# Second half's gate, up and down in the next layer's order, stack regions that change roles, and one pool of eight PSUM banks

## The edit

The second half's gate and up pieces 6 to 11 (kinds g, i, j) go from the end of a layer to the next layer's order, ahead of w. The two stack regions, the weights and the hidden activations are laid out in one region of 75776 bytes in which they swap ends from layer to layer, and with that the conditions for gate and up, for their second steps and for the stacking transfers change. All eight PSUM banks form one pool, from which each event takes adjacent banks. `probs` has four slots in sliding layers. The plan's durations and likings are new, and one branch on the weights' second part replaces eight.

```diff
-RING = 3
 SUPERS = 2 * GROUPS
 LAYERS = 2 * B
-USES_RING = "QPATBOLG"
+BANKS = 8
+SWITCH = 0.1
...
-               [("W", 0, p) for p in halves] + [("W", 1, p) for p in halves if final],
+               [("W", h, p) for h in range(1 + final) for p in halves],
                [("Z", r) for r in self.lns], [("L", r) for r in self.lns],
-               [("G", k) for k in range(12)], [("I", k) for k in range(12)], [("J", k) for k in range(12)],
+               [("G", k) for k in self.tail], [("I", k) for k in self.tail], [("J", k) for k in self.tail],
...
+            out += [[(kind, k) for k in range(6, 12)] for kind in "gij"]
...
+            queries = i in (0, 1, 3)
+            return [parts] + pads + (read if queries else [(("g", 11), 0)] if p else [])
...
-            older = [(("V",) + self.key_tiles[n - 2], 0)] if n >= 2 else []
+            m = n - self.slots
+            older = [(("V",) + self.key_tiles[m], 0)] if m >= 0 else [] if self.opening or n >= self.slots // 2 else [(("j", 11), 1)]
...
+                "Z": [("ACT", 0.21, 0.05), ("DVE", 1.6, 0.1)],
+                "L": [("PE", 0.9, 0.2), ("ACT", 1.02, 0.05), ("DVE", 1.22, 0.15)],
+                "G": [("PE", 1.82, 0.2), ("ACT", 0.6, 0.05)], "I": [("DVE", 0.7, 0.1)],
+                "J": [("ACT", 0.62, 0.1), ("POOL", 1.29, 0.1)], "x": [("POOL", 5.5, 0.1)],
...
-            after = {1: ("w", 1, 1), 2: ("Y", 0, 1), 3: ("Y", 1, 1), 4: ("W", 0, 1) if self.causal else ("X", 1),
-                     5: ("X", 3)}[r]
-            older = self.lns[self.lns.index(r) - 1] if r != self.lns[0] else None
-            return [[(after, 1 if after[0] in "wW" else 0)], [(("L", older), 0)] if older else []][step]
+            after = {0: [], 1: [(("w", 1, 1), 1)], 2: [(("Y", 0, 1), 0)], 3: [(("Y", 1, 1), 0)]}[r]
+            if self.causal and r == 1:
+                after = []
+            return [after, [(("L", r - 1), 0)] if r > self.lns[0] else []][step]
         if kind == "L":
             r = e[1]
-            read = [(("P", c), 0) for c in range(self.chunks)]
-            read = {1: [], 2: [(("Q", 1, 0), 0)] + read, 3: [(("Q", 1, 1), 0)] + read,
-                    4: [(("G", 5), 0)], 5: [(("G", 11), 0)]}[r]
+            read = {0: [], 1: [(("g", 11), 0)], 2: [(("Q", 1, 0), 0)], 3: [(("Q", 1, 1), 0)]}[r]
+            if r >= 2:
+                read = read + [(("P", c), 0) for c in range(self.chunks)]
             return [[(("Z", r), 1)] + read, [], []][step]
...
-        if kind == "G":
+        if kind in "Gg":
             k = e[1]
-            gate = [(("I", k - 2), 0)] if k >= 2 else [(("V", 7, self.keys[1][-2]), 0)]
-            return [[(("L", 2 + k // 6), 2), (last_b, 0), (("F", "gu", 1), 0)], gate][step]
-        if kind == "I":
-            return [(("G", e[1]), 1)] + ([(("J", e[1] - 2), 1)] if e[1] >= 2 else [])
-        if kind == "J":
-            return [[(("I", e[1]), 0), (last_b, 0)], []][step]
+            older, own = ("I", "i")[kind == "g"], kind == "G"
+            turned = [(("L", 2 + k // 6), 2), (("F", "gu", 1), 0)] if own else []
+            if k >= 2 and (own or k >= 8):
+                gate = [((older, k - 2), 0)]
+            else:
+                gate = [(("S", 1, 1, 5), 0)] if own else []
+            return [turned, gate][step]
+        if kind in "Ii":
+            k, own = e[1], kind == "I"
+            return [((("g", "G")[own], k), 1)] + ([((("j", "J")[own], k - 2), 1)] if k >= (2 if own else 8) else [])
+        if kind in "Jj":
...
+            before = [(last_b, 0)] if k in (4, 5) else [(("W", 0, 1), 0)] if k >= 6 and own else []
+            return [[((("i", "I")[own], k), 0)] + before, []][step]
...
-            return {"wp": [(("S", 1, 0, 5), 0)], "gu": [(("B", 6 + e[-1], 1), 0)] if e[1] == "gu" else [],
+            return {"wp": [(("S", 1, 0, 5), 0)], "gu": [(("B", 5, len(self.b_units[1]) - 1), 0)],
...
+        def choice(e, start):
+            at = [released(bank) for bank in range(BANKS)]
+            width = self.banks_of(e)
+            fits = {n: max(at[n:n + width] + [start]) for n in range(BANKS + 1 - width)
+                    if None not in at[n:n + width]}
+            if not fits:
+                return None, None
+            begin = min(fits.values())
+            def idle(n):
+                return 0 <= n < BANKS and at[n] is not None and at[n] <= fits_at
+            best = None
+            for n, fits_at in fits.items():
+                if fits_at <= begin + 1e-9:
+                    beside = idle(n - 1) + idle(n + width)
+                    if best is None or beside < best[0]:
+                        best = beside, n
+            return begin, tuple(range(best[1], best[1] + width))
...
+                    if steps[step][0] == "PE" and (kind == "V") != quarters:
+                        key += like["turn"]
...
-        ring = ctx.enter_context(nc.psum_tensor("ring", [P, RING, 2, 512], F32))
-        opsum = ctx.enter_context(nc.psum_tensor("opsum", [P, 2, 512], F32))
+        ring = ctx.enter_context(nc.psum_tensor("ring", [P, BANKS, 512], F32))
...
-        r_z = region(73728)
-        q_st = [at(f"q_st{p}", r_z + 34816 * p, [MAX_ROWS, 2, 8, HALF], BF16) for p in range(2)]
-        k_st = [at(f"k_st{p}", r_z + 34816 * p + 16384, [MAX_ROWS, 8, KPAD], BF16) for p in range(2)]
-        w_gu_sb = at("w_gu_sb", r_z, [P, 2, 2, 2 * HIDDEN], F32R)
-        h_hi = [at(f"h_hi{h}", r_z + 24576 + 24576 * h, [P, M_HID, HALF], F32R) for h in range(2)]
-        h_lo = [at(f"h_lo{h}", r_z + 36864 + 24576 * h, [P, M_HID, HALF], F32R) for h in range(2)]
+        r_z = region(75776)
+        k_st = [at(f"k_st{p}", r_z + 57344 * p, [MAX_ROWS, 8, KPAD], BF16) for p in range(2)]
+        q_st = [[at(f"q_st{p}{n}", r_z + (18432 + 8192 * n if p == 0 else 49152 - 8192 * n), [MAX_ROWS, 8, HALF], BF16)
+                 for n in range(2)] for p in range(2)]
+        w_gu_sb = [at(f"w_gu_sb{i}", r_z + 51200 * i, [P, 2, 2, 2 * HIDDEN], F32R) for i in range(2)]
+        h_at = [[r_z + (24576 + 4096 * m if i == 0 else 47104 - 4096 * m) for m in range(M_HID)] for i in range(2)]
+        h_hi = [[at(f"h_hi{i}{m}", h_at[i][m], [P, HALF], F32R) for m in range(M_HID)] for i in range(2)]
+        h_lo = [[at(f"h_lo{i}{m}", h_at[i][m] + 2048, [P, HALF], F32R) for m in range(M_HID)] for i in range(2)]
...
-        probs = at("probs", r_p, [P, 2, HG, HALF], F32)
-        gate = at("gate", r_p, [P, 2, HALF], F32)
-        hid = at("hid", r_p + 4096, [P, 2, HALF], F32)
+        probs = [at("probs_causal", r_p, [P, 2, HG, HALF], F32), at("probs_sliding", r_p, [P, 4, HG, HALF // 2], F32)]
+        gate = [at("gate0", r_p + 16384, [P, 2, HALF], F32), at("gate1", r_p, [P, 2, HALF], F32)]
+        hid = [at("hid0", r_xt + 18432 + 4096, [P, 2, HALF], F32), at("hid1", r_p + 4096, [P, 2, HALF], F32)]
...
+                        if kind == "G" and k < 2:
+                            for p in range(2):
+                                act.wait_ge(stack_in[p][1], 192 * (a + 1))
+                        elif kind == "g" and k < M_HID + 2:
+                            act.wait_ge(pv_done, V_BASE[a])
+                        act.activation(gate[buffers][:, k % 2, :], pair_of(a, e)[:, 0, :], ACT.Silu,
...
+                        if h:
+                            act.wait_ge(down_ready, 4 * b + 2)
                         else:
-                            act.wait_ge(pv_done, V_BASE[a + 1] - 1)
-                        act.activation(gate[:, k % 2, :], ring[:, slot_of(a, e), 0, :], ACT.Silu,
-                                       scale=DEQUANT).then_inc(gate_done, 1)
-                    elif kind == "J":
-                        h, m = divmod(e[1], M_HID)
-                        act.wait_ge(hid_done, 12 * a + e[1] + 1)
-                        act.activation(h_hi[h][:, m, :], hid[:, e[1] % 2, :], ACT.Copy).then_inc(h_hi_done, 1)
+                            act.wait_ge(b_ready, B_BASE[a] + plan.b_base[6 if m < 4 else SUPERS])
+                        act.activation(h_hi[b % 2][m][:], hid[buffers][:, e[1] % 2, :], ACT.Copy).then_inc(h_hi_done, 1)
...
-                if opens and sg >= 2:
-                    pe.wait_ge(o_copied, SUPERS * a + sg - 1)
-                elif opens and a:
-                    pe.wait_ge(down_res, 4 * a - 1 + sg)
+                bank = bank_of(a, ("V", sg, plan.keys[hf][0]))
...
-            first = [work.index((a, ("G", 0))) for a in range(LAYERS)]
-            last = [work.index((a + 1, ("w", 1, 1))) + 1 for a in range(LAYERS - 1)] + [len(work)]
-            done = 0
-            for n0, n1 in zip(first, last):
-                run(work[done:n0])
-                with pe.If(has_second > 0):
-                    run(work[n0:n1], True)
-                with pe.Else():
-                    run(work[n0:n1], False)
-                done = n1
+            first = work.index((0, ("G", 0)))
+            run(work[:first])
+            with pe.If(has_second > 0):
+                run(work[first:], True)
```

(108 more changed lines are left out.)

309 lines of the change are left out of this document (168 added, 141 removed), and 8 rows, old and new, of the table w.

## The program it belongs to

```python
x = x + attn_a(layernorm(x), W1, b1, Wp, bp)       # causal, 16 heads
x = x + ffn(layernorm(x), w_gate, w_up, w_down)
x = x + attn_b(layernorm(x), Wq, Wk, Wv, Wo, last_k_init, last_v_init)  # window 64
x = x + ffn(layernorm(x), w_gate, w_up, w_down)

def ffn(x, w_gate, w_up, w_down):   # hidden 768, weights are integers / 127
    gate = einsum('bsd,hd->bsh', x, wg)
    up = einsum('bsd,hd->bsh', x, wu)
    return einsum('bsh,dh->bsd', silu(gate) * up, wd)
```

## The kernel as it stood

| what | before |
|---|---|
| median of 3 runs | 1573.93 us (1567.78 to 1575.43) |
| profiled execution: its own time, span | 1573.12 us, 1571.4 us |
| TensorE busy | 1311.6 us, 83% of the span |
| VectorE, ScalarE, GpSimd busy | 918.6, 792.6, 391.3 us |
| chain that ended last | TensorE 61%, ScalarE 16%, VectorE 10% |
| mean granted TensorE clock | 0.949 of full speed |

### Profiler output for the unedited kernel

How to read it: one execution, slowest core, us unless ns; L and a number is a source line. 1 busy time by engine, 2 the same in 40 slices (tenths; PEclk the granted TensorE clock), 3 DMA queues, 4 the chain that set the end, 5 groups by cost and what they waited for, 6 DMA issues and landing times.

```text
span 1571.4 us, 24919 instructions
## 1 busy us (share of the span) xinstructions
PE 1311.6 (83%) x9601; PEld 828.5 (53%) x9601; DVE 918.6 (58%) x1628; ACT 792.6 (50%) x1130; POOL 391.3 (25%) x383
## 2 busy tenths in 40 slices
PE   2688988898788997889788898889898889887986
PEld 2533347655663335766664333766576333475666
DVE  4468734465548863546546874545554787354652
ACT  2255665356434566435544467435644556643562
POOL 1331123212342113311334121321133321231122
PEclk9999989899989998999999999889989999998999
DMA  8530111423260021232425011133325201114130
GB/s 295 177 89 16 55 56 48 131 68 117 91 184 19 16 87 64 62 112 63 154 69 140 19 55 49 55 101 90 119 81 152 61 22 49 63 64 135 48 117 27
DMA packets 103525, 134.42 MB, mean 86 GB/s; under 512 B 29056, under 2 KB 88768, under 8 KB 100160
## 3 DMA queue, kind: packets, MB, share of 16 engines
q1 hardware_dynamic: 103392, 132.57, 27.1%
HBM read 51.45 MB, written 11.61 MB: 40 GB/s over the span
## 4 chain that ended last, share of the span: by engine, by line
PE 61%; ACT 16%; DVE 10%; POOL 4%; issue 3%; SPq 3%; DMA 3%; POOLq 0%; ACTq 0%; DVEq 0%
PE opsum L1200 12%; ACT probs L998 10%; PE ring L1170 8%; PE ring L1236 6%; PE ring L1149 6%; PE ring L1237 6%; DVE peak L760 6%; PE ring L1126 5%; PE opsum L1256 3%; PE opsum L1261 3%; SPq L1427 2%; ACT L940 2%; PE ring L1095 2%; DVE xt_lo L734 2%; PE ring L1096 2%
## 5 line engine op out<-in xcount | busy, mean ns | idle before, releaser
L760 DVE TENSOR_REDUCE peak<-ring 128x1 f32<-128x640 f32 (+5 forms) x480 | 473.8, 1007 | 167.3 <-PE ring L1126 165.1
L998 ACT ACTIVATE probs<-ring 128x1024 f32<-128x1024 f32 (+3 forms) x480 | 395.3, 852 | 308.7 <-PE ring L1170 213.7
L1149 PE MATMUL ring<-k_st,q_st 96*128 96x192 bf16 (+4 forms) x1280 | 251.7, 303 | 63.3 <-ACT probs L998 22.3
L1200 PE MATMUL opsum<-probs,V 128*32 128x512 f32 (+5 forms) x2816 | 234.6, 415 | 48.4 <-ACT probs L998 25.5
L1170 PE MATMUL ring<-q_st,k_st 98*128 98x512 bf16 (+5 forms) x1408 | 245.5, 286 | 21.6 <-DMA q_st<-peak_b 7.3
L1149 PEld LDWEIGHTS ring<-k_st,q_st 96*128 96x128 bf16 x1280 | 104.6, 100 | 168.3 <-ACT probs L998 57.2
L1236 PE MATMUL ring<-xt_hi,w_gu_sb 128*128 128x512 f32 x384 | 163.4, 425 | 35.1 <-DVE xt_lo L734 35.1
L1170 PEld LDWEIGHTS ring<-q_st,k_st 98*128 98x128 bf16 (+1 forms) x1408 | 97.8, 99 | 166.7 <-issue 73.0
L697 POOL TENSOR_TENSOR onf<-onf,o_hi 128x512 fp32r<-128x512 f32 x64 | 81.6, 1275 | 376.9 <-ACT o_hi L1017 376.7
L702 POOL TENSOR_TENSOR h_lo<-hid,h_hi 128x512 fp32r<-128x512 f32 x96 | 124.4, 1308 | 201.5 <-ACT h_hi L1035 201.3
L691 POOL TENSOR_SCALAR_AFFINE_SELECT probs<-probs 128x512 f32<-128x512 f32 x128 | 82.1, 644 | 329.7 <-ACT probs L998 329.3
(11 more groups left out here) (113 smaller groups left out, 1848.8 us busy)
## 6 DMA issues: line engine op xcount, KB each, us to landing
q_st<-q_part SPq DMA_DIRECT2D x192, 128.0 KB, 2.4
w_gu_sb<-img_gu SPq DMA_DIRECT2D x16, 1536.0 KB, 6.6
k_st<-k_part SPq DMA_DIRECT2D x144, 128.0 KB, 2.4
w_qkv<-img_qkv SPq DMA_DIRECT2D x8, 1536.0 KB, 6.4
on_hi<-o_hi SPq DMA_DIRECT2D x64, 128.0 KB, 2.7
on_lo<-onf SPq DMA_DIRECT2D x64, 128.0 KB, 2.8
k_st<-k_part SPq DMA_DIRECT2D x48, 144.0 KB, 2.5
x_next<-in_x SPq DMA_DIRECT2D x4, 1024.0 KB, 6.0
```

What stands on the lines that cost most here:

```text
L760: dve.tensor_reduce(dst, heads_of(slot_of(a, e), unit, plan.a_width(i)), AX.X, ALU.max).then_inc(a_max, 1)
L998: act.activation(probs[0:rows, n % 2, h:h + heads, 0:w], heads_of(slot_of(a, e), unit, w)[0:rows], ACT.Exp).then_inc(exp_done, 1)
L1149: pe.matmul(flat(slot)[:, per * n + c:per * n + c + d], q, k_st[p][0:SP_ROWS, head, first_key + c:first_key + c + d], start=(per * n % 512 ...
L1200: last = pe.matmul(opsum[32 * h:32 * h + 32, sg % 2, q0 - HALF * hf:q1 - HALF * hf], V[0:rows, j, HG * g + h, :, :].rearrange("p d o -> p ...
```

## Expected

TensorE was taken to set the pace, busy 1311.6 of 1571.4 us. Gains of 49, 17 and 11 us (77) less 24 for table loads made net 53, from 1574 to about 1522 us, range 1472 to 1568 us.

## Measured

The edit saved 8.3% of the run time.

| what | after | beside before |
|---|---|---|
| median of 4 runs | 1440.93 us (1437.8 to 1449.58) | 1571.67 us (4 runs) |
| ratio | 0.9173, 95% interval 0.9132 to 0.9215 | 131 us less |
| profiled execution, its span | 1447.9 us | 1571.4 us |
| TensorE busy | 1264.0 us, 87% | 1311.6 us, 83% |
| VectorE, ScalarE, GpSimd busy | 916.2, 780.0, 394.5 us | 918.6, 792.6, 391.3 us |

The matmuls are the same 9601. TensorE's idle time falls from 259.8 to 183.9 us (span less busy time), and its busy time by 47.6 us. The profiled execution of after is its slowest, 8.7 us above the median and at a mean clock of 0.958 where the others had 0.965 to 0.967, so sums read from its trace are that much too long.

The account below looks back on a forecast made before the run.

Parts of the forecast that it names:

- Filler at the boundaries: Layer boundaries: early first-half gate and up, late second-half work fill TensorE's holes; 49 us idle, 17 us clock back.
- The middles: Middle of the causal layers' attention: freely placed banks win back a fifth of 56 us TensorE idle, 11 us.
- More table loads: ScalarE: gate pieces mixed with exponentials add four loads a layer, 48 us, about half on the path: minus 24 us.
- The forecast's way to the other side: Scattered fill-in pieces, ten further loads a layer stall probabilities; late gate and down; near 1600 us; slower chance 0.14.

## Afterwards

### Why the prediction missed its range, though its direction held

The forecast was 1522 us, with a range down to 1472; the kernel takes 1440.93 us where it took 1571.67 (ratio 0.9173, 0.9132 to 0.9215). **The main cause of the gain is the renewed plan, and not the structure that the forecast priced.** In the old layout, with its fixed bank pairs and two probability slots, the new durations, the likings by half and a price on changing TensorE's tiling bring it to 1473.88 us, 99 us less (ratio 0.9376). The new layout, pool and slots under the old durations, with no price on the tiling but with likings by half, give 32 us (1543.12 us, ratio 0.9802). The forecast had no term for the plan; its three terms made 53 us.

- *Filler at the boundaries (49 us of idle time and 17 us of clock back).* The sizes came near and the mechanism didn't hold, so the nearness is in part luck. TensorE's idle time in the seven boundaries fell by 33.5 us (78.9 to 45.4), and its busy time at the lower clock from 68.2 to 37.6 us, which is worth 15 us. The boundaries shrank by 62 us (448 to 386); the other 13 or so are matmul work that moved into the attentions. But the first half's gate and up do not start before the attention has ended: in the new order the first gate piece still stands behind the last weighing. The structure alone left the boundaries as they were (453 us, 87 of them idle), the plan alone took them to 416 us and their idle time to 51. The boundary to a causal layer shrinks most because first score passes now go ahead of the last down and of two of four projections. The new layout permits this and the new plan uses it.
- *The middles (11 us of idle time, causal layers only).* This is the term that was mis-sized. The attentions gave 54 us: 12 in the causal layers and 43 in the sliding ones, of which the forecast had counted none. In the causal attentions the idle time fell by 35 us (87.9 to 53.0), three times the forecast; they took over some work of the boundaries. In the sliding ones it hardly fell (37.2 to 34.1 us); there TensorE's busy time fell by 40 us (336.5 to 296.7). The forecast took the matmul work as unchanged, which the count of 9601 matmuls bears out, and so held the busy time fixed. An estimate of its fall: 8 us are less time at the lower clock (33.8 to 17.1 us, half of the difference), 14 us are changes of tiling between weighing and the score passes (54 in a sliding layer before, 24 after; 0.24 us for in and out by the starts of the matmuls), and the rest, some 17 us, is projections and transposes that moved into the boundary behind. The Trainium skill (TensorEngine Tiling (Array Packing), Key Properties) says that a change of tiling mode drains TensorE; the late starts in the trace agree with that. Over all stages weighing's waits for the probabilities fell from 44.9 to 5.5 us; in the sliding layers a new wait took their place, below.
- *More table loads (24 us lost).* This step had the wrong sign. Gate pieces were not mixed with exponentials; the loads fell from 51 to 47. Whether a load would cost half of its time was not measured; with 65 loads of 1.283 us the plan alone is still 99 us faster.
- *A cost that was not foreseen.* The change loads 3.1 MB of gate and up weights just ahead of a layer's last but one row of maxima, an 8 KB transfer that the next pass needs. TensorE stands 6.6 us in each sliding layer, then runs at the lower clock. With the two loads moved behind the last row, and every compute engine's order unchanged, the kernel takes 1412.03 us (ratio 0.8974 to before), 31 us less than after, and the idle time in the four sliding attentions falls to 6.1 us. So the change hid a part of what its structure is worth: beyond the plan alone it gives 33 us as it stands, and 62 us with the loads moved.
- *The forecast's way to the other side*, stalls of the probability stream up to 1600 us, did not occur.

What stays open: how the gain of the plan divides. The old structure with the new durations and likings by half, but with no price on changes of tiling, took 1520.33 us, 55 us less than before and 44 more than with the price. Changes of tiling alone account for about 12 of the 44 (by the starts); 25 us of the difference lie in boundaries where there is no weighing, so much of it is the order that the search came to. What the search for likings by half gives by itself was not measured either; it is in the 99 us and in the 32. Undoing the bank pool alone (1547.18 us) or the boundary alone (1519.69 us) in the new kernel cost 105 and 78 us, more than the whole structure gives, so neither is the price of its part. Two sets of likings that the planner held equal differed by 9 us on the chip by the ratios and 15 by the medians. Slots of the probabilities were not tried by themselves.

### What to carry to other kernels

Where a planner fixes the order of work, new durations, finer likings and a price for each change of the array's tiling can be worth more than new buffers: try the plan by itself in the old structure before crediting the structure. Undoing one part of a jointly tuned kernel can cost more than all parts gave; here, adding plan or structure to the kernel before gave numbers that sum. Issue bulk loads behind the small transfers that the next step waits for, and read a stretch with 90% busy TensorE for its clock, its group starts and the work that could stand elsewhere, not for its share.

### What the runs showed of the hardware

- A transfer of 8 KB that was issued 1.4 us after two loads of 1.5 MB each (332.32 and 333.72 us) released TensorE only at 343.47 us; in the run with the loads moved the wait was gone from the sliding attention.
- The idle 6.65 us was followed by matmuls at the lower level: groups of four with 192 columns took 0.85 us there and 0.49 us elsewhere, and the granted clock of the stretch from 343.4 to 347.4 us was 0.51.
- Entering and leaving the tiling of 32 columns cost about 0.09 and 0.15 us in the starts of the matmuls. It does not hang on the number type: a bf16 score group with tiles of 64 columns also starts 0.42 us after the mask group before it (374.80 and 375.22 us in the kernel before), against 0.33 us for tiles of 128 columns:

```profile
374.14 0.49 PE L1126 MATMUL ring<-mask_b,ident_b 128*128 128x384 bf16 x2
374.47 0.49 PE L1170 MATMUL ring<-q_st,k_st 98*128 98x192 bf16 x4
374.80 0.49 PE L1126 MATMUL ring<-mask_b,ident_b 128*128 128x384 bf16 x2
375.22 0.31 PE L1170 MATMUL ring<-q_st,k_st 98*64 98x64 bf16 x4
```

- A table load took 1.283 us in all runs, and in the kernel after ScalarE's next instruction started within 0.02 us of its end. The Trainium skill (ScalarE: Activation LUTs, What ACT_TABLE_LOAD costs) has the same 1283 ns, and adds 1380 ns of drain to each; here the rows show none, with 0.2 us for the activation behind it:

```profile
211.98 1.28 ACT L1026 ACT_TABLE_LOAD   x1
213.28 0.20 ACT L1026 ACTIVATE table<-table 128x1 f32<-128x1 f32 x1
213.38 0.19 ACT L1014 ACTIVATE std<-mv 128x4 f32<-128x4 f32 x1
213.59 1.28 ACT L1026 ACT_TABLE_LOAD   x1
```
